# Reordered Strassen passes: where the first products, the rank products and the kernel rows stand in each engine's program

**Profiler page.** One profiled execution on the slowest core, in us unless ns is written; L12 is line 12 of the kernel. 1 busy time (PEld: TensorE's weight loads), 2 busy tenths in 40 slices (PEclk: granted clock), 3 DMA queues, 4 the chain that ended last, 5 costly groups with the idle time before them and its releaser, 6 DMA issues. The chain is left out here.

```text
span 2642.2 us, 50583 instructions
## 1 busy us (share of the span) xinstructions
PE 2367.7 (90%) x15202; PEld 2183.7 (83%) x15203; DVE 1363.0 (52%) x2115; ACT 773.2 (29%) x1143; POOL 986.3 (37%) x723
## 2 busy tenths in 40 slices
PE   8968888898989777887778799999999997999999
PEld 6858888898989777877778688888888877999998
DVE  4337665757576666666665312111211115777776
ACT  3113232323232334333333211111111113444443
POOL 2024444435444233333333705023410005666665
PEclk9979899999999888888889899999999998999999
DMA  4243343333334244344344534434433327777775
GB/s 170 89 117 110 105 125 108 122 113 124 121 109 141 81 134 135 118 130 128 105 131 141 176 118 128 134 114 140 127 95 95 95 81 240 256 257 262 254 259 193
DMA packets 221501, 375.44 MB, mean 142 GB/s; under 512 B 25427, under 2 KB 143764, under 8 KB 217620
## 3 DMA queue, kind: packets, MB, share of 16 engines
q1 hardware_dynamic: 161124, 251.76, 30.1%
q10 hardware_dynamic: 54704, 105.92, 12.1%
q0 software_dynamic: 5632, 17.24, 1.9%
HBM read 250.35 MB, written 124.49 MB: 142 GB/s over the span
## 5 line engine op out<-in xcount | busy, mean ns | idle before, releaser
L1921 PE MATMUL p_x<-w_hi,x_hi 128*128 x1040 | 405.8, 390 | 15.6 <-DVE x_lo L1874 15.6
L1922 PE MATMUL p_x<-w_lo,x_hi 128*128 x1040 | 405.5, 390 | 0.0
L1923 PE MATMUL p_x<-w_hi,x_lo 128*128 x1040 | 405.5, 390 | 0.0
L1879 DVE COPY x_out<-p_x 128x512 f32<-128x512 f32 x65 | 44.9, 691 | 394.7 <-PE p_x L1923 394.7
L1921 PEld LDWEIGHTS p_x<-w_hi,x_hi 128*128 128x128 f32 x1040 | 195.9, 188 | 56.6 <-issue 15.8
L1545 PE MATMUL p_x<-t_hi,m_hi 128*128 128x256 f32 x768 | 220.9, 288 | 18.0 <-issue 8.3
L1223 DVE TENSOR_TENSOR x_lo<-x_raw,x_hi 128x1024 fp32r<-128x1024 f32 x109 | 188.1, 1739 | 93.0 <-ACT x_hi L1039 92.8
L1922 PEld LDWEIGHTS p_x<-w_lo,x_hi 128*128 128x128 f32 x1040 | 195.9, 188 | 40.8
L1923 PEld LDWEIGHTS p_x<-w_hi,x_lo 128*128 128x128 f32 x1040 | 195.8, 188 | 40.7
L1546 PE MATMUL p_x<-t_lo,m_hi 128*128 128x256 f32 x768 | 219.3, 286 | 0.0
L1547 PE MATMUL p_x<-t_hi,m_lo 128*128 128x256 f32 x768 | 219.0, 285 | 0.0
(11 more groups left out here) (372 smaller groups left out, 6468.8 us busy)
## 6 DMA issues: line engine op xcount, KB each, us to landing
x_raw<-xt_dram SPq DMA_DIRECT2D x124, 512.0 KB, 4.1
x_raw<-x_dram SPq DMA_DIRECT2D x132, 256.0 KB, 2.8
x_dram<-x_out ACTq DMA_DIRECT2D x130, 256.0 KB, 3.1
x_dram<-x_out ACTq DMA_DIRECT2D x64, 512.0 KB, 5.9
x_sb<-x_dram SPq DMA_DIRECT2D x64, 512.0 KB, 5.1
out_dram<-out_sb ACTq DMA_DIRECT2D x64, 512.0 KB, 2.7
t_raw<-kpad_dram SPq DMA_DIRECT2D x64, 384.0 KB, 3.7
t_raw<-kpad_dram SPq DMA_DIRECT2D x64, 320.0 KB, 4.4
```

The costliest lines, as they stand in the source:

```text
L1921: pe.matmul(out, x_hi[:, k, :], hi, start=(k == 0), stop=False)
L1922: pe.matmul(out, x_hi[:, k, :], lo, start=False, stop=False)
L1923: last = pe.matmul(out, x_lo[:, k, :], hi, start=False, stop=(k == KB - 1))
```

**Starting point.**

- median of 3 runs: 2647.13 us (2639.61 to 2647.68)
- the profiled execution: 2643.72 us, span 2642.2 us
- TensorE busy: 2367.7 us (90% of the span)
- VectorE, GpSimd, ScalarE busy: 1363.0, 986.3, 773.2 us
- first pass, 580 to 640 us: TensorE busy 54.53 of 60 us, granted clock 0.94
- second pass, 1120 to 1180 us: TensorE busy 44.11 of 60 us, granted clock 0.86
- DMA: 142 GB/s over the span

**Computes.**

```python
x = x + (x @ W.T + 2 * sum_e gate_e * (x @ A_e.T) @ B_e.T)       # layer 0: top-2 of 8 experts, rank 16, by token
x = x + (x @ W1.T + b1 + 2 * (x @ lora_A[slot]) @ lora_B[slot])  # layer 1: one of 32 adapters per batch, rank 16
x = x + x @ weight[expert].T                                     # layer 2: one of 8 weights per batch
K = 2 * Re(sum_n Ct[h, n] * exp(dtA[h, n] * arange(1024)))       # layer 3: a convolution kernel per step h,
x = x + mask(length) * (irfft(rfft(x) * rfft(K)) + D * x)        # causal, along the features
```

**Modification.** On TensorE the left half of the next tile's first products moves from behind P6 to behind P7, the right half from behind P7 to behind R12, the turned ranks to the end of the tile, the last ranks from behind P6 to behind P3, and the kernel rows of the second pass from in front of R11 to behind P4. VectorE, ScalarE and GpSimd get orders that fit: in the first pass `gated` is earlier, in the second the angles stand ahead of the low part of B11, the tables ahead of that of B22, and ScalarE's `waves` ahead of two high parts. `gh` changes its place in SBUF, and a wait of ScalarE for all split matrices becomes one of VectorE.

```diff
@@ -646,10 +646,10 @@
         c_raw = sb("c_raw", [P, OH])
         late = nc.sbuf_base
         stage = sb("x2_out", [P, 2, TB // 2, KH, STEPS])
+        gh = sb("gh", [P, 4, TOK], F32R)
         s_x = sb("s_x", [P, 2, SB])
         s_u = sb("s_u", [P, 2, SB])
         s_p = sb("s_p", [P, 2, SB])
-        gh = sb("gh", [P, 4, TOK], F32R)
         m_raw_a = nc.alloc_sbuf_tensor_at("m_raw_a", [P, KB, OH], F32, offset=late)
         g_hi, g_lo, h1_hi, h1_lo = [gh[:, n, :] for n in range(4)]
         ba_hi, ba_lo = both(nc, "ba_tile", [P, 2, P], ctx)
@@ -996,9 +996,9 @@
                     split_b(t)
                     add_t1(t + 1, t)
                     add_t2(t + 1, t)
-                    split_ba(t + 1)
                     split_pa(t + 1, 1)
                     add_t3(t + 1, t)
+                    split_ba(t + 1)
                     if not last:
                         split_pa(t + 2, 0)
                     add_t4(t + 1, t)
@@ -1143,7 +1143,6 @@
                 m_hi_part(0, 6)
                 c_hi_part(0)
                 t_hi_part(0, T4)
-                act.wait_ge(m_ready, 8)
 
                 def step(t):
 
@@ -1152,12 +1151,12 @@
                     x_hi_part(t + 1, B21, (group_done, group(t, "P2")))
                     x_hi_part(t + 1, B11, (group_done, group(t, "P1")))
                     keep_p(t, 0)
+                    keep_u(t, 0)
                     t_hi_part(t + 1, T1)
-                    keep_u(t, 0)
+                    t_hi_part(t + 1, T2)
+                    x_hi_part(t + 1, B22, (group_done, group(t, "P3")))
                     tokens_lo(t + 1, 0)
-                    t_hi_part(t + 1, T2)
                     tokens_lo(t + 1, 1)
-                    x_hi_part(t + 1, B22, (group_done, group(t, "P3")))
                     tokens_lo(t + 1, 2)
                     tokens_lo(t + 1, 3)
                     t_hi_part(t + 1, T3)
@@ -1194,10 +1193,10 @@
                     if n is not None:
                         t_hi_part(n, T1)
                     keep_u(u, 1)
+                    waves(j)
                     if n is not None:
                         t_hi_part(n, T2)
                         x_hi_part(n, B22, (group_done, group(u, "P3")))
-                    waves(j)
                     if n is not None:
                         t_hi_part(n, T3)
                     c21(u, 1)
@@ -1452,36 +1451,36 @@
                 m_lo_part(0, 2)
                 m_sum_part(0, "S4")
                 take_tokens(0, 3)
+                t_lo_part(0, T1, reader=T2)
                 m_sum_part(0, "S3")
-                t_lo_part(0, T1, reader=T2)
+                m_lo_part(0, 3)
+                t_lo_part(0, T3)
+                t_lo_part(0, T2, reader=T4)
+                m_lo_part(0, 4)
                 gates(0)
-                for i in range(3, 8):
-                    if i == 4:
-                        t_lo_part(0, T3)
-                    if i == 5:
-                        t_lo_part(0, T2, reader=T4)
-                    if i < 7:
-                        m_lo_part(0, i)
+                m_lo_part(0, 5)
+                m_lo_part(0, 6)
                 c_lo_part(0)
                 t_lo_part(0, T4)
+                dve.wait_ge(m_ready, 8)
 
                 def step(t):
 
                     x_lo_part(t + 1, B12)
+                    gated(t)
                     x_lo_part(t + 1, B21)
-                    gated(t)
                     x_lo_part(t + 1, B11)
                     b_lo(t)
+                    t_lo_part(t + 1, T1, reader=T2)
                     ranks1(t)
+                    x_lo_part(t + 1, B22)
                     take_tokens(t + 1, 0)
                     take_tokens(t + 1, 1)
-                    t_lo_part(t + 1, T1, reader=T2)
-                    x_lo_part(t + 1, B22)
                     c22_mix(t)
+                    c11(t)
+                    c12(t)
                     take_tokens(t + 1, 2)
                     take_tokens(t + 1, 3)
-                    c11(t)
-                    c12(t)
                     t_lo_part(t + 1, T3)
                     gates(t + 1)
                     c22(t)
@@ -1515,14 +1514,15 @@
 
                     if n is not None:
                         x_lo_part(n, B21)
-                        x_lo_part(n, B11)
                     b_lo(u)
                     k_angles(j)
                     if n is not None:
+                        x_lo_part(n, B11)
                         t_lo_part(n, T1, reader=T2)
-                        x_lo_part(n, B22)
                     k_tables(j)
                     c22_mix(u)
+                    if n is not None:
+                        x_lo_part(n, B22)
                     c11(u)
                     c12(u)
                     if n is not None:
@@ -1653,7 +1653,7 @@
                     pe.wait_ge(c21_out, 2 * u + 2)
                     operands(1)
                     product("P1", p_x, *of_x(B11), start=True)
-                    if t is not None:
+                    if t is not None and not new:
                         turn_gates(t)
                     pe.wait_ge(t_ready, rest_of(n, T1))
                     pe.wait_ge(c12_out, u + 1)
@@ -1663,23 +1663,23 @@
                     pe.wait_ge(x_kept, 2 * u + 4)
                     operands(3)
                     product("P6", p_x, *of_t(T2), start=False)
-                    if t is not None:
-                        last_ranks(t)
-                    if ahead:
-                        first_products(t + 1, 0)
                     pe.wait_ge(x_ready, split_of(n, B22))
                     pe.wait_ge(p_kept, 2 * u + 4)
                     operands(4)
                     product("P3", p_y, *of_x(B22), start=False)
+                    if t is not None:
+                        if new:
+                            turn_gates(t)
+                        else:
+                            last_ranks(t)
+                    if t is not None and new:
+                        last_ranks(t)
                     pe.wait_ge(t_ready, rest_of(n, T3))
                     pe.wait_ge(u_kept, 2 * u + 4)
                     operands(5)
                     product("P7", p_x, *of_t(T3), start=False)
                     if ahead:
-                        first_products(t + 1, 1)
-                        turn_ranks(t + 1)
-                    if j is not None:
-                        kernel_rows(j)
+                        first_products(t + 1, 0)
                     if t is not None:
                         pe.wait_ge(h1_ready, t * 3 + 3)
                     elif not new:
@@ -1688,13 +1688,19 @@
                     operands(7)
                     ranks(0, 0, p_z)
                     ranks(0, 1, p_y)
+                    if ahead:
+                        first_products(t + 1, 1)
                     pe.wait_ge(t_ready, rest_of(n, T4))
                     pe.wait_ge(c22_mixed, u + 2)
                     operands(6)
                     product("P4", p_x, *of_t(T4), start=False)
+                    if j is not None:
+                        kernel_rows(j)
                     pe.wait_ge(c22_out, u + 1)
                     ranks(2, 1, p_w, start=True)
                     ranks(2, 0, p_x)
+                    if ahead:
+                        turn_ranks(t + 1)
 
                 pe.sem_inc(group_done, len(GROUPS))
                 pe.sem_inc(tok_done, SUB)
```

**Outcome.** Change in run time: -2.3%.

The kernel after takes 2583.54 us (median of 4 runs, 2576.26 to 2590.32), before 2645.82 us in the runs beside it: ratio 0.9768, 95% interval 0.9736 to 0.98. The change makes the kernel faster by 62 us, where about 150 us were forecast, and the time lies above the stated range.

A forecast was written before the change was run, and what follows sets the result against it. TensorE was taken to bound both passes, almost never without work except at waits. From 2647 us, 110 off the second pass and 40 off the first gave about 2497; predicted 2495, 8 times in 10 between 2450 and 2565.

The forecast's parts named there:

- about 150 us were forecast: Whole kernel: 110 us off the second pass and 40 us off the first, from 2647 us to about 2497.
- the stated range: Whole kernel: time between 2450 and 2565 us, 8 times in 10, around a predicted 2495 us.
- P4 follows the mix at once: Second pass: with the kernel rows behind P4, its limit is the mix, done 0.69 us after the mix starts.
- The angles start one residue earlier, which brings the mix forward by 2.5 us: Second pass, VectorE: angles start one residue earlier, half of the 5.03 us pair, 2.5 us.
- The forecast's case for a slower kernel: Rows' store delays VectorE 7 us a tile; first-pass right products wait 5 us for by_token: about 2662 us; slower 0.04.
- The matmuls at half clock may give back up to 2 us a tile, 10 us counted: Second pass, TensorE: half-clock matmuls behind the long wait may return up to 2 us more a tile; 10 us counted.
- 7 us a tile were forecast: Second pass: P4 starts 7.4 us earlier, less 1 us for kernel rows: 6.4 us a tile, about 100 in 16.
- three waits of 59.6 us: First pass, TensorE: waits before last ranks, first products and turned ranks, 28.1 + 15.2 + 16.3 us, all go.
- 20 us against them for the right half of the split adapters (by_token): First pass: new wait for by_token's rebuilt right half, covered only by R11 and R12; 1 to 2 us a tile, 15 tiles.
- the 40 us forecast: First pass: net gain of about 40 us, from 59.6 us of waits removed and 20 us of new wait.

**Why the forecast had the direction right and the size wrong.**

In this part P1 to P7 are a tile's seven products, R11 and R12 two products of the low ranks, T1 to T4 the differences that GpSimd makes, and the mix is VectorE's sum that P4 waits for; a low part is the small rest of an operand, which VectorE makes from ScalarE's high part.

The main cause of the gain is that waits of TensorE were moved under other work. In the second pass, which went from 565.4 to 538.2 us, its idle time fell from 122.6 to 84.5 us. In the first pass, which went from 682.0 to 657.8, it fell by only 7.8 us, since new waits stand in place of the old; the other 16.4 us are that the same 4571 matmuls took 589.6 us in place of 606.0, at a mean granted clock of 0.96 in place of 0.93. The main cause of its smallness is that each pass then ran into the next link of the same circle of engines: in the second pass VectorE's chain in front of P4, which starts only when P1 of the same tile is done, and in the first pass T4, which stands behind a split that waits for a transfer. Moving VectorE's angles out of that chain (with buffers of their own for the rows' results) took the kernel to 2512.24 us, moving T4 alone to 2555.92, where the change itself gave 2583.54.

**The second pass as a circle.** One tile, from the start of P4 (at 1059.98, 1127.04, 1125.74 and 1127.92 us) to the start of the next P4, in us from the timelines (low part: VectorE's of B21; it waits for ScalarE's high part, and that for the sum that is kept of P1):

| kernel | P4 to low part | low part to mix | mix to next P4 | circle |
|---|---|---|---|---|
| before | 13.0 | 18.0 | 5.6 | 36.6 |
| the change | 16.4 | 17.0 | 0.8 | 34.2 |
| rows in front of R11 again | 13.1 | 16.1 | 5.0 | 34.1 |
| VectorE's and ScalarE's orders of before | 15.4 | 18.1 | 0.7 | 34.3 |

- *P4 follows the mix at once.* The forecast said so, and it held: 5.6 us fell to 0.8.
- *The angles start one residue earlier, which brings the mix forward by 2.5 us.* This step failed. The residue of B11 moved from ahead of the angles to behind them, but it still stands ahead of the tables and the mix, so nothing of its time left the way to the mix; only the residue of B22, 1.2 us, did. Measured: 18.0 to 17.0 us (17.7 to 17.1 in the mean of the tiles). With the rows in front of R11 again, the same orders of VectorE took 16.1 us: with the rows behind P4 VectorE also waits for GpSimd's split of b (0.56 and 0.52 us in this tile), which stands behind the store of the rows. The forecast's case for a slower kernel had that store hold VectorE back by 7 us a tile; it was about 1 us. And the 2.5 us were not the residue's own time: it takes 1.2 us alone, and the rest is VectorE standing still while GpSimd adds, which hits the operations that VectorE has at that time. After the change it hit the angles, 4.96 us for three operations that take 0.70 us when GpSimd rests.
- *The matmuls at half clock may give back up to 2 us a tile, 10 us counted.* This failed too, with the sign turned. A wait of 4.4 us is left in front of P4, and behind it P4 ran at a granted clock of 0.50, the level of 1.2 GHz, where the products ahead of the wait had 1.00, 2.4 GHz: it took 5.5 us in place of 3.0. Before, it was R11 and R12 that ran at half clock (0.50 from 1091.2 to 1096.5 us), so the loss was moved and not removed: over the pass the same 3586 matmuls took 453.7 us, 10.8 more than before. With the kernel rows behind P4 as well (0.7 us; the forecast had 1), the first part of the circle grew by 3.4 us.
- The forecast took the time of the mix as fixed in the tile and did not follow what starts VectorE's chain. What TensorE saves in front of P4 comes back as a chain that starts as much earlier, so only the circle's length counts: 7 us a tile were forecast, 2.4 us came off in the tile of the table (before, tiles took 35.3 to 36.6 us), 1.7 us in the mean of the pass.

That the chain behind P1 is what held the second pass is shown by taking work out of it: with the residue of b and the angles put ahead of the low part of B21, into time in which VectorE had been idle, the pass fell to 464.8 us, from 525.2 with buffers of their own for the rows alone. The landing of the rows' store was not that limit: with those buffers nobody waits for it before the angles, and the waits in front of P4 stayed (78.5 us in 15), though the pass got 13 us shorter.

**The first pass.** The forecast took three waits of 59.6 us away, and they went (2.7 us left). It set 20 us against them for the right half of the split adapters (by_token); that cost 3.8 us. The step that failed is that it put the left half at nothing. GpSimd splits it ahead of T4, and the split waits for the adapters' transfer (13.22 us in one tile). The order and the wait were there before the change (8.98 us in one tile, 124.2 in 14; 143.4 in 14 after), but ScalarE then waited only 10.8 us for T4 over the pass, and after the change 102.5. From the second tile on, the transfer is issued 34.8 to 41.2 us after the start of the tile's first product, 33.9 to 35.0 before; why it is later was not tested. T4 holds ScalarE, and ScalarE the sums that P6 and P3 wait for: 54.8 us of waits, where 7.7 us stood before (in each, one wait of 6 to 7.5 us is at the change of passes). With T4 alone put ahead of that split the first pass fell from 657.8 to 623.5 us, and the whole to 2555.92 us: with that one order the first pass gained 58 us, more than the 40 us forecast. But the clock has a part in this that the forecast had not counted in the first pass: matmuls took 576.1 us there, at a granted clock of 0.98. So it is partly luck that the 24 us of the change itself came as near to 40 as they did. The 21.3 us in front of P3 stayed; a late transfer of x is the rival for them (ScalarE waited 84.0 us for x there, 32.2 after the change), and no run tested it.

**What does not add.** Kernel rows behind P4 alone, and the new orders of VectorE and ScalarE alone, each gave the second pass about 34.2 us a tile (2588.60 and 2587.72 us in all), as both do. The table shows where the second half goes: with both, the low part to mix is 17.0 instead of 16.1 us and P4 took 5.5 us instead of 4.6 (VectorE's old order) or 3.0 (rows in front). What does add lies in different passes: T4 first took 35 us off the kernel with buffers of their own for the rows (2577.72 to 2542.96). Taken off the 2512.24 us, that would be about 2477 us, an estimate from these runs; T4 first and the early angles were not run together.

**What to carry to other kernels.**

Where engines run fixed programs that wait for each other, price a move by the length of the circle it lies in, not by the wait that it removes: write down what starts each engine's chain, and see which part of the circle the moved work leaves. An operation that is moved but stays ahead of the same result buys nothing by itself. A sum of waits is not the whole gain either: here the same matmuls took 16 us less in one pass and 11 us more in the other. Where VectorE and GpSimd work at the same time, a mean from the profile holds the other engine's time as well, and that time stays when the operation goes.

**What the runs showed of the hardware.**

- These operations of VectorE, with two SBUF operands each, stood still while GpSimd's additions ran: the three products of the angles took 4.96 us beside two additions in the kernel after (1146.78 to 1151.93) and 0.70 us without; two residues of b took 5.77 us beside GpSimd's T1 and T2, 1.41 us alone. The Trainium skill, "SBUF — State Buffer", section "Who interferes with whom", says that a VectorE instruction with two SBUF inputs contends with a GpSimd instruction that reads SBUF, and calls the contention an exclusive lock. The trace agrees: 4.96 against 0.70 us. It is not only these: in the kernel before, three operations of the angles that add an offset to one SBUF tile took 2.85 us beside GpSimd's T3, and 0.68 us after the change with no addition beside them.
- Behind a short wait TensorE's clock can fall to half after the engine has started again. With the angles ahead of the low part of B21, P4 waited 2.44 us; in one tile its 24 matmuls took 3.1 us, in the tile before, with the same wait, 4.6 us. The windows of the longer P4 (its first 1.2 us, then the rest; granted clock 0.98, then 0.50) and of the shorter one (1.00):

```profile
1116.80:1118.00 1.20, 1.17 (x9) 1.17 (x10) 1.20 (x2) 0.00 (x0) 0.00 (x0) 0.98 0.27 62
1118.00:1121.40 3.40, 3.40 (x18) 3.18 (x17) 2.24 (x3) 0.00 (x0) 0.00 (x0) 0.50 0.62 179
1146.70:1149.90 3.20, 3.17 (x27) 3.04 (x28) 3.20 (x4) 0.00 (x0) 0.00 (x0) 1.00 0.26 65
```

- The second, 12 KB store of the kernel rows landed a median of 5.1 us after its issue before the change and 6.8 us after it. It goes with the place of the rows: 6.5 to 7.0 us in the five other kernels that make them behind P4, 5.0 with the rows in front of R11 again. What it meets there was not tested.
